# Other places for the second element's projections, and their second half added one pair later, in two of four attentions

### What does this kernel compute?

```python
def xattn(q, k, v, mask):                 # q = layernorm(x), k = v = ctx_1024
    qm = split_heads(q @ Wq.T + bq)       # 16 heads of 8
    km = split_heads(k @ Wk.T + bk)
    vm = split_heads(v @ Wv.T + bv)
    scores = einsum('bnlh,bnph->bnlp', qm, km) / sqrt(8)
    attn = softmax(where(mask, scores, FILL), axis=-1)
    out = einsum('bnlp,bnph->bnlh', attn, vm)
    return merge_heads(out) @ Wo.T + bo
x = x + xattn(...)
```

### Which lines change?

The eight projections stand at steps 4, 8, 9, 12, 13, 16, 17, 21 in place of 5, 9, 10, 11, 12, 13, 16, 17. DVE adds its half in the step behind the one in which PE projects and ACT evicts, where it was the same step. The second element's values come at step 20 (19 before), in front of the last query projection. The work of the steps around it (the turn of the second element's normalized tokens, the first element's output, the next stage's router) moves by a step, and the counts that the semaphores are waited for follow. No operation is added or left out.

```diff
-        LATER_AT = dict(zip((5, 9, 10, 11, 12, 13, 16, 17), LATER))
-        VALUES_AT = 19
+        LATER_AT = dict(zip((4, 8, 9, 12, 13, 16, 17, 21), LATER))
+        VALUES_AT = 20
...
         def evicted(r, g, keys):
+            if (r, g, keys) == (1, 3, False):
+                return 18
             return 9 * r + (LATER if r else EARLIER).index((g, keys)) + 1
+        def values_evicted(r):
+            return 17 if r else 9
...
# PE
                 def later_projection(g, keys):
                     if g or not keys:
-                        n = added(1, g, keys) - 1
-                        pe.wait_ge(s[t + "_ev_dve"], n)
+                        pe.wait_ge(s[t + "_ev_dve"], added(1, g, keys) - 1)
+                    if (g, keys) == (3, False):
+                        pe.wait_ge(s[t + "_ev_act"], values_evicted(1))
...
-                    if p == 7:
+                    if p == 6:
                         pe.wait_ge(s[t + "_ev_dve"], added(1, 0, True))
                         turn_x(t, 1)
                     if p == VALUES_AT:
+                        pe.wait_ge(s[t + "_ev_dve"], added(1, 3, True))
+                        stack_values(t, 1, 7)
+                    if p == 24:
                         pe.wait_ge(s[t + "_ev_dve"], added(1, 3, False))
-                        stack_values(t, 1, 7)
-                    if p == 23:
-                        pe.wait_ge(s[t + "_ev_act"], 18)
                         turn_normalized(0, 7)
-                    if p == 24:
+                    if p == 25:
                         outputs(0, 7)
                     if p == 29:
                         turn_x(*after)
-                    if p == 31:
+                    if p == 32:
                         route(*after)
...
# ACT: ready_tokens(t, 1) at 6 for 7, copy_normalized(0, 7) at 24 for 23,
#      ready_router(*after) at 33 for 32 (33 as before where "f1" is next)
# DVE
-                    if p in LATER_AT:
-                        stacked(t, 1, *LATER_AT[p])
-                    if p == 2:
+                    if p - 1 in LATER_AT:
+                        stacked(t, 1, *LATER_AT[p - 1])
+                    if p == 1:
                         ready_spread(t, 1)
...
# add_output(0, 7) at 25 for 24, ready_spread(*after) at 26 for 25,
# ready_normed(*after) at 28 for 27, ready_logits(*after) at 32 for 31
```

More of the change, by code:

```diff
@@ L1114, in attention @@
                         ready_tokens(*after)
-                    if p == (33 if after[0] == "f1" else 32):
+                    if p == 33:
                         ready_router(*after)
@@ L1136, in values_out @@
             def values_out(t, r, bank):
-                act.wait_ge(s[t + "_proj"], 9 * r + 9)
+                act.wait_ge(s[t + "_proj"], values_evicted(r))
                 nc.scalar.copy(vals_pad[:, :, :, 0:8], ps[:, bank, :].rearrange("p (k h i) -> p k h i", k=CT, i=8)) \
@@ L1461, in attention @@
                         add_output_bias(0)
-                    if p == 24:
+                    if p == 25:
                         add_output(0, 7)
-                    if p == 25:
+                    if p == 26:
                         ready_spread(*after)
-                    if p == 27:
+                    if p == 28:
                         ready_normed(*after)
-                    if p == 31:
+                    if p == 32:
                         ready_logits(*after)
```

### What did one profiled run look like?

One profiled execution on the slowest core, in us unless ns is written; L12 is line 12 of the kernel. 1 busy time (PEld: TensorE's weight loads), 2 busy tenths in 40 slices (PEclk: granted clock), 3 DMA queues, 4 the chain that ended last, 5 costly groups with the idle time before them and its releaser, 6 DMA issues. The chain is left out here.

```text
span 1256.2 us, 27421 instructions
## 1 busy us (share of the span) xinstructions
PE 1062.7 (85%) x10504; PEld 798.9 (64%) x10504; DVE 776.0 (62%) x2418; ACT 699.3 (56%) x1402; POOL 105.6 (8%) x181
## 2 busy tenths in 40 slices
PE   3989999997877996778959899999977769968788
PEld 1566577874555894456826665778745558934578
DVE  3586487558875335885235864875688753368932
ACT  1566376338773444785415663763388634458843
POOL 2000000111011111000000000001100112010000
PEclk9999999997898898899979999999989989969999
DMA  5500000012000003001040000000220000030010
GB/s 142 145 2 2 1 2 2 1 58 79 1 2 1 1 1 101 2 2 52 5 119 1 2 2 1 2 2 1 70 67 2 2 1 1 1 101 2 2 51 9
DMA packets 36340, 32.68 MB, mean 26 GB/s; under 512 B 6295, under 2 KB 28526, under 8 KB 36078
## 3 DMA queue, kind: packets, MB, share of 16 engines
q1 hardware_dynamic: 36206, 30.88, 8.5%
HBM read 30.35 MB, written 0.52 MB: 25 GB/s over the span
## 5 line engine op out<-in xcount | busy, mean ns | idle before, releaser
L1071 ACT ACTIVATE prob<-prob,negmax 128x512 f32<-128x512 f32 x256 | 170.7, 718 | 20.0 <-DVE negmax L1403 19.8
L911 PEld LDWEIGHTS ps<-big,keysT 128*128 128x128 f32 x1184 | 144.6, 192 | 8.2 <-DVE keysT L1631 4.4
L911 PE MATMUL ps<-big,keysT 128*128 128x128 f32 x1184 | 146.6, 276 | 2.8 <-DVE keysT L1631 2.7
L1324 DVE CUSTOM_DVE_ANT_0 prob<-ps,bias 128x768 f32<-128x768 f32 x128 | 121.3, 952 | 42.4 <-PE ps L647 42.1
L1195 ACT ACTIVATE keysT<-ps,bup_f 128x256 f32<-128x256 f32 x244 | 102.2, 477 | 57.7 <-PE ps L887 57.5
L1403 DVE CUSTOM_DVE_ANT_0 prob<-ps,bias 128x512 f32<-128x512 f32 x192 | 124.4, 686 | 15.2 <-PE ps L732 14.1
L1020 ACT ACTIVATE prob<-prob,negmax 128x768 f32<-128x768 f32 x128 | 120.0, 937 | 13.2 <-DVE negmax L1324 7.2
L732 PE MATMUL ps<-kst,qst_m 64*128 64x512 f32 x256 | 70.5, 536 | 61.8 <-DVE negmax L1403 60.5
L887 PE MATMUL ps<-xnT,big 128*128 128x256 f32 x448 | 107.7, 385 | 5.0 <-ACT keysT L1195 5.0
L1641 DVE SCALAR_TENSOR_TENSOR tok<-ps,comb,tok 128x128 f32<-128x128 f32 x192 | 57.5, 344 | 80.1 <-PE ps L911 77.5
L647 PE MATMUL ps<-keysT,qm 64*128 64x512 f32 (+1 forms) x512 | 98.8, 503 | 7.5 <-DVE qm L1309 2.9
(11 more groups left out here) (190 smaller groups left out, 1595.2 us busy)
## 6 DMA issues: line engine op xcount, KB each, us to landing
big<-in_L_ffn_We_dram SPq DMA_DIRECT2D x4, 1024.0 KB, 7.5
big<-in_L_ffn_W_dram SPq DMA_DIRECT2D x4, 1024.0 KB, 7.9
big<-in_L_ffn_We_dram SPq DMA_DIRECT2D x16, 128.0 KB, 5.8
big<-in_L_ffn_rw_dram SPq DMA_DIRECT2D x2, 1024.0 KB, 5.6
big<-in_L_ffn_sw_dram SPq DMA_DIRECT2D x4, 512.0 KB, 8.4
tok<-in_ctx_dram SPq DMA_DIRECT2D x6, 256.0 KB, 3.3
ctxT<-in_ctxT_dram SPq DMA_DIRECT2D x6, 256.0 KB, 4.0
wkv<-in_L_xattn_Wkv_dram SPq DMA_DIRECT2D x1, 1024.0 KB, 7.5
```

What stands on the lines that cost most here:

```text
L911: m = mm(ps[:, 4 + n % 2, P * k:P * k + P], hT[:, u % 8 // 2, u % 2, P * k:P * k + P], w, start=(c == 0), stop=(c == nch - 1))
L1071: f(p, p, ACT.Exp, bias=negmax[:, u % 32:u % 32 + 1], scale=-1.0).then_inc(s[t + "_exped"], 1)
L1324: v.tensor_tensor_reduce(out=prob[:, u % 4, 0:nk], in0=sc, in1=bias0[:], scale=-scale, scalar=NEVER, op0=ALU.add, op1=ALU.min, accum_out=n ...
```

### How long did it take before?

| | before |
|---|---|
| median of 3 executions | 1258.49 us (1254.99 to 1260.15) |
| profiled execution, its time | 1257.98 us |
| its span in the profile | 1256.2 us |
| busy PE / DVE / ACT | 1062.7 / 776.0 / 699.3 us |
| DVE, bias and maximum of a unit in these stages (L1403) | 686 ns |
| ACT, exponential of a unit (L1071) | 718 ns |
| DVE, copy of a half of a turned pair (L1412) | 686 ns |
| the four stages with such units | about 281 to 365, 493 to 579, 906 to 991, 1115 to 1198 us |

### Faster or slower?

About level: a run takes 0.35% more time than it did.

The changed kernel takes 1261.35 us (median of 20 executions, 1258.95 to 1267.06), the kernel before 1258.34 us (20 executions, 1252.5 to 1262.2). The ratio is 1.0035, with a 95% interval of 1.0022 to 1.0048: slower by 0.35%, where about 0.35% faster was forecast.

The account below looks back on a forecast made before the run. DVE was taken to pace the steps wherever not kept waiting; 6.4 and some 1 us saved against 6.3 us new idle gave about 1.1 us per stage, 4 to 5 us of four stages: 1254 us, range 1243 to 1262.

Parts of the forecast that it names:

- DVE's wait for ACT's eviction goes: Steps with projections: DVE, adding one step later, no longer waits for ACT; about 4.6 + 1.8 = 6.4 us per stage.
- At steps 9, 13 and 17 a new wait comes: Chained projections wait for DVE's addition, DVE idles 4.7 us; with the first projection's 1.6 us, 6.3 us new idle.
- Sum: 1.1 us less per stage: Per stage: 6.4 us and some 1 us saved against 6.3 us new idle; 4 to 5 us over four stages.
- some 1 us: Product steps 10 and 11: some 1 us more that they no longer lose per stage.
- The end of a stage moves by a step without a longer chain: End of each stage: moves by one step, with no longer chain.
- The way to a slower time: Chained projections and later router cost as counted, old waits hidden: 1.5 us more per stage, 1264.5 us; slower by over 0.5%: 0.15.

Follow-up runs that it names:

- that with its last part put back: Changed kernel with next stage's statistics, normalization, router product, logits and ACT's router part back at the steps of before: 1262.65 us, ratio 1.0038 to the kernel before.

### Why was the prediction wrong?

The forecast was 1254 us, 4 to 5 us faster; the kernel became slower by 0.35% (0.22% to 0.48%), 1261.35 us for 1258.34. The main cause is TensorE's granted clock. The same products, in an order that leaves PE idle at other places, ran longer at 1.2 GHz, and that cost more than the removed waits brought. The number that shows it: with five extra products, that nobody reads, in each of the steps 9, 13 and 17 of the changed attentions, so that PE isn't idle there, the changed kernel took 1246.12 us in place of 1261.35.

In the profiled executions the change made the four loops 2.7 us shorter (a loop is such an attention from its first pair's scores to its last pair's) and the two stretches between the second attention and the fourth 6.7 us longer. Point by point:

- *DVE's wait for ACT's eviction goes, about 6.4 us per stage.* Right: in the fourth stage's loop 6.7 us of it stood before, and none after.
- *At steps 9, 13 and 17 a new wait comes, since a projection must wait for DVE's addition at the end of that step; 1.3, 1.7 and 1.7 us, and 6.3 us of new idle time per stage in all.* The mechanism is right, and so is the size at full clock: with the clock held by the five extra products the three waits were 1.16, 1.59 and 1.59 us in the second of the four stages, and DVE's waits for PE's scores came to 6.5 us in its loop. The step that failed is that the durations were taken from rows at full clock and carried over. In 9 of 12 such places of the changed kernel half clock followed on PE's idle time in front of the projection, in the same step or the next; in one of them the key projection took 1.94 us for 1.06, DVE's wait was 2.75 us, and the next step lost another 0.87 us. In the changed kernel's four loops these waits for scores came to 8.2, 9.6, 9.8 and 11.8 us. Step 13 was 4.2 to 5.1 us and step 14 2.0 to 3.4 us; with PE held busy by five products they were 4.2 and 2.0 us in all four.
- *Sum: 1.1 us less per stage.* Twelve loops with the new places (the changed kernel, that with its last part put back, that with extra products behind the loops) average 77.5 us, twelve without them 77.8 us: (309.29 + 314.90 + 305.39) / 12 against (312.01 + 310.61 + 311.13) / 12. So only 0.3 us per stage was won in the traces. Single loops of the new order ran from 74.07 us, at a mean clock of 0.95, to 81.31 us, at 0.81. At full clock the forecast was too small: from pair 7's scores to pair 31's the fourth attention took 58.51 us in the old order and 55.54 in the new one, both at a clock of 1.00 and without extra products inside. Steps 10 and 11, which no longer hold a projection beside products with the values, took 3.12 and 2.95 us there in the old order and 1.99 and 2.21 us in the new one: 1.9 us, where the forecast gave them some 1 us.
- *The end of a stage moves by a step without a longer chain, so it costs nothing.* This is the second step that failed, and in the traces the larger one: right of the chain, which up to the third attention is longer by less than 0.1 us, and wrong of the time. That part alone, on the kernel before, cost 3.4 us (ratio 1.0029, 1.0013 to 1.0045). The two stretches between the second attention and the fourth were 263.2 and 263.3 us long in the two traces with the old end, and 269.4 to 271.4 us in the four with the new one and no extra products there. The work is the same; in the first stretch of three of these four traces the third attention's first element runs at 1.2 GHz, and in the second stretch of the same three the last products with the values take 3.1 to 3.5 us for 1.93. With extra products behind the loops of both kernels, the changed kernel was 8.0 us faster than the other (1252.05 and 1260.02 us), and its two stretches 3.4 us shorter; their clock was 0.99 there, and 0.97 and 0.96 in the other.
- *The way to a slower time: chained projections and later router cost as counted, old waits hidden by slack, 1264.5 us.* It came close to the measured time by luck, for it had the wrong reason: at full clock the stage with the chained projections is 3.0 us shorter, and the later router costs less than 0.1 us up to the third attention.

What stays open is how the new order decides where the clock falls. PE's last wait in front of the products with the values is 1.6 us with the new end, where it was 1.1, but that doesn't settle it: with ten extra products in the loops the first stretch had the new end and took 134.38 us, much as before (133.81), and with extra products behind the loops of the kernel before these products ran at half clock (3.6 us) behind the old wait of 1.07 us. So the sum of the two stretches was longer in all four traces with the new end, and which of them pays, and where, was not the same in all. Nor was the kernel before run with its own loops held at full clock; from pair 7 on two of its four loops were at 1.00 anyhow, and the other two were 1.3 and 0.5 us longer than those.

### What carries over to other kernels?

Where PE waits on another engine, price a new order at both clock levels: look in the windows for a granted clock below 1.00 behind PE's idle time, and take the durations at half clock for what follows. A short stretch of idle PE can be worth filling with products that nobody reads, if they end before the wait does: five in each of three steps (1.38 us) made the kernel 1.0% faster than the kernel before here, ten (2.50 us) gained nothing. And when a small reordering makes a kernel slower, compare the clock of stretches whose code did not change before looking for a longer chain.

### What did the runs show of the hardware that was not expected?

- A product of 128x128 by 128 columns in f32 stands as two records in the trace. Ten of them took 2.50 us and five 1.38 us, 0.25 to 0.28 us each.
- One kernel's executions can differ by the clock more than the change is worth: with ten extra products in the loops, three executions took 1252.75 to 1253.39 us at a mean granted clock of 0.960, and the other seven 1263.88 to 1266.74 us at 0.942 to 0.946.
- Idle time shorter than a step was enough: behind 1.59 us without work, in a stretch where PE was busy for 1.39 us of 3.20, the clock was 0.50 for the next 5.2 us. It was not always so: in step 9 of the same loop PE idled for 1.87 us, and the query projection behind it took 0.64 us, at full clock. The Trainium skill, "TensorE: Matmul & The Clock Gate", section "HAM oscillation — how this bites in real kernels", describes a matmul kernel whose loop waits for DMA and which falls back to the low clock in every turn of it. The trace agrees in kind, with a shorter wait and not every time: of the changed kernel's four loops three had step 14 at 3.29 to 3.44 us, at half clock, and one at 1.99 us.
